# An expert layer on TensorE: the last product down of each block takes all 128 partitions instead of the tail's 48

### Which function is being tuned?

```python
for e in range(E):                                   # E = 16, I = 176, H = 256
    a = _swiglu(xt @ expert_up_w[e].T)               # up: 256 -> 2 x 176, silu(g) * u
    out = out + cw[:, e:e + 1] * (a @ expert_down_w[e].T)   # down: 176 -> 256
```

### What was edited?

The last of the five products down, low part of the tail's activation times the tail's weights, read partitions 0 to 47 of both operands. It now reads all 128 partitions of both, so that the contraction has 128 rows as in the four products before it. The columns stay 256. The helper `words` loses its argument for the number of rows. No other instruction, tile or wait is changed. With partitions 64 to 111 the product now takes in the low part of the activation times the low part of the tail's weights as well; the other added rows are zero.

```diff
-            def words(b, first, n, rows=P):
+            def words(b, first, n):
-                return W[0:rows, bass.ds(expert[b] + NSH, 1), first:first + n].rearrange("p a n -> p (a n)")
+                return W[:, bass.ds(expert[b] + NSH, 1), first:first + n].rearrange("p a n -> p (a n)")
...
                 nc.tensor.matmul(out_u, al[u % 2][:, m], words(u, UPW, H), start=False, stop=False)
-                nc.tensor.matmul(out_u, al[u % 2][0:TAIL, tl], words(u, 2 * HIW, H, TAIL), start=False,
-                                 stop=True).then_inc(y_ps, 1)
+
+                nc.tensor.matmul(out_u, al[u % 2][:, tl], words(u, 2 * HIW, H), start=False, stop=True).then_inc(y_ps, 1)
```

### What does the profiler show before the change?

The page is one execution under the profiler, slowest core; times in us unless marked ns, Lnnn a source line. Parts: engine busy times, 40 slices in busy tenths (PEclk is TensorE's granted clock), DMA queues, the critical chain, the costliest instruction groups (busy, mean ns, idle before and its releaser), DMA issues. The chain is left out here.

```text
span 704.4 us, 13734 instructions
## 1 busy us (share of the span) xinstructions
PE 625.1 (89%) x3946; PEld 410.9 (58%) x3946; DVE 506.3 (72%) x1458; ACT 380.2 (54%) x907; POOL 332.0 (47%) x541
## 2 busy tenths in 40 slices
PE   2949889999999999998997989779999999999966
PEld 2747433434334444443333767667788888888755
DVE  4999978888888687768466677856655556556458
ACT  4446347666666556547583452537745555555440
POOL 4535524535233128245578775707983343443400
PEclk9979969999999999989787989999999999999979
DMA  8239947724040404221141535647333334333187
GB/s 278 96 134 281 352 150 222 198 59 111 12 122 2 121 2 121 101 86 54 55 168 51 182 129 190 231 125 261 88 119 118 107 107 120 111 107 116 69 311 300
DMA packets 65019, 98.03 MB, mean 139 GB/s; under 512 B 12114, under 2 KB 49746, under 8 KB 64692
## 3 DMA queue, kind: packets, MB, share of 16 engines
q1 hardware_dynamic: 57796, 77.33, 35.1%
q0 software_dynamic: 6864, 19.01, 7.2%
q10 hardware_dynamic: 288, 0.82, 0.4%
HBM read 52.77 MB, written 42.14 MB: 135 GB/s over the span
## 5 line engine op out<-in xcount | busy, mean ns | idle before, releaser
L1274 ACT ACTIVATE Pr<-bank 128x512 f32<-128x512 f32 (+3 forms) x384 | 166.0, 495 | 101.5 <-PE bank L2023 97.1
L1128 POOL DMA_INDIRECT expert_rows<-Y,YIX x79 | 77.0, 974 | 112.9 <-DVE YIX L1806 83.5
L1395 DVE TENSOR_REDUCE mxA<-bank 128x1 f32<-128x128 f32 (+3 forms) x256 | 112.6, 483 | 22.8 <-PE bank L1919 22.7
L2023 PE MATMUL bank<-Qs,Ks 99*128 99x512 bf16 (+3 forms) x384 | 122.6, 346 | 5.9 <-DMA Qs<-MT 2.8
L1919 PE MATMUL bank<-Ks,Qs 96*128 96x512 bf16 (+3 forms) x384 | 123.6, 339 | 1.9 <-DVE mxA L1395 1.3
L1112 POOL TENSOR_TENSOR tick<-ident 128x1 f32<-128x1 f32 x128 | 26.7, 208 | 158.0 <-ACT Pr L1274 157.1
L1395 DVE TENSOR_REDUCE mxB<-bank 128x1 f32<-128x512 f32 x128 | 81.5, 681 | 13.6 <-PE bank L1919 13.4
L2009 PE MATMUL bank<-Pr,Vst 128*32 128x512 f32 (+3 forms) x768 | 86.4, 524 | 4.4 <-POOL Pr L1114 4.4
L2243 PE MATMUL bank<-W,xh 128*128 x316 | 85.0, 351 | 2.9 <-issue 2.9
L1079 POOL DMA_INDIRECT chosen_rows<-Hx,pos x64 | 70.0, 1094 | 26.4 <-issue 17.5
L1828 DVE TENSOR_TENSOR act_a<-bank,sg 128x176 f32<-128x176 f32 x79 | 27.0, 341 | 75.3 <-ACT sg L1321 75.3
(11 more groups left out here) (246 smaller groups left out, 1334.9 us busy)
## 6 DMA issues: line engine op xcount, KB each, us to landing
G<-chosen_rows SPq DMA_DIRECT2D x79, 132.0 KB, 2.1
Wraw<-in_wexp SPq DMA_DIRECT2D x16, 608.0 KB, 5.4
Z<-expert_rows SPq DMA_DIRECT2D x16, 512.0 KB, 10.2
qk_parts<-AP SPq DMA_DIRECT2D x16, 384.0 KB, 5.8
Qs<-qk_parts SPq DMA_DIRECT2D x16, 384.0 KB, 4.5
Ks<-qk_parts SPq DMA_DIRECT2D x8, 768.0 KB, 9.2
qk_parts<-AP SPq DMA_DIRECT2D x16, 256.0 KB, 5.6
Vst<-Vall SPq DMA_DIRECT2D x8, 512.0 KB, 9.9
```

What stands on the lines that cost most here:

```text
L1128: nc.gpsimd.indirect_dma_start(out=zd, out_offset=bass.IndirectOffsetOnAxis(ap=YIX[:, b:b + 1], axis=0), in_=Y[b % YRING], in_offset=None) ...
L1274: nc.scalar.activation(Pr[(2 * s + j // 2) % 4][:, j % 2, 0:w], ebank[p % RING][:, 0:w], ACT.Exp, scale=SCALE).then_inc(exp_done, EXP)
L1395: nc.vector.tensor_reduce(dst, mbank[u % RING][:, 0:w], AX.X, ALU.max).then_inc(m_red, 1)
L2023: nc.tensor.matmul(ebank[p % RING][:, 0:CH - q0], Ks[slot][0:NAUG, j, kt * P:(kt + 1) * P], Qs[slot][0:NAUG, qc, j, q0:CH], start=True, st ...
```

### How fast was the old version?

| what | value |
| --- | --- |
| median of 3 runs | 702.53 us (702.41 to 704.34) |
| the profiled execution, its own time | 706.15 us |
| span of its trace | 704.4 us |
| PE busy | 625.1 us (89%) |
| PEld busy (weight loads) | 410.9 us (58%) |
| VectorE, ScalarE, GpSimd busy | 506.3, 380.2, 332.0 us |
| share of the chain that ended last: L2243, L2271 | 12%, 3% |
| matmul at L2271, x79, first and last start | 478.1 to 668.5 us |

### Did it help?

New time over old: 0.9662, so faster.

With all 128 partitions in the last product down the kernel takes 679.99 us, the median of 10 runs (673.57 to 682.46), against 703.43 us for the kernel before (10 runs, 699.16 to 704.87). The ratio is 0.9662, with a 95% interval of 0.9628 to 0.9695. The profiled execution took 680.47 us, its span 678.7 us.

A forecast was written before the change was run, and what follows sets the result against it. TensorE's products were taken to set the pace of the 79 blocks. 79 x 0.40 = 31.6 us at most, less about 5 us lost early, leaves some 26.5 us: 702.5 - 26.5 = 676 us, between 669 and 689 us.

The forecast's parts named there:

- direction: Whole kernel: faster, from 702.5 to 676 us, with a chance of 0.95 of faster by over 0.3%.
- mechanism: Last product down and next products up: a weight load cannot hide behind a product of another height; about 0.40 us a block.
- price per block: TensorE's chain: 0.20 us at the 48-row product plus 0.2 us or more at six products up, together about 0.40 us.
- time lost again: Some 13 early blocks, weights still being split: GpSimd, busy 9.01 us of 10, holds them; about 5 us lost.
- The rival within the forecast: Start of the products up: excess is the block's own and stays; only half comes back, near 689 us; no separate chance.
- The rival of a lower granted clock: 190 us of blocks: denser products lower TensorE's clock a tenth, costing 19 us, about 721 us; slower end's chance 0.02.

### Why was the prediction right?

The forecast was 676 us, between 669 and 689 us; the kernel took 679.99 us. Its direction, its mechanism and its price per block held, and the time lost again was a little larger than allowed.

- **The main cause: a product of 48 rows between products of 128 rows makes TensorE wait twice, once on the way down in height and once on the way back.** The forecast took 0.40 us a block from it, 0.20 us at the short product and 0.20 us or a little more at the products up behind it. With 128 rows the short product fell from 0.31 to 0.11 us on the chain of waits and the six products up from 1.16 to 0.95 us; the undisturbed blocks went from 2.37 to 1.97 us each.
- **That it is the change of height, and not the short load, rests on the same work run in two orders.** A second 48-row product beside the first cost 0.11 us a block in the undisturbed blocks (707.81 us in all, against 704.07 us for the kernel before). The same product put elsewhere among the 128-row ones cost 0.52 us a block there (740.06 us). One rival is left: the two products side by side read the same operands, so a repeated load of one operand might be cheap by itself; it would not explain that the full-height load behind a short product comes late, too.
- **Where the heights divide.** With 64 rows instead of 48 the time stayed at 703.79 us, with 96 rows it was 680.88 us. So 48 and 64 rows behave alike and 96 rows like 128. The page "TensorEngine Tiling (Array Packing)" of the Trainium skill lists tilings of 128, 64 and 32 rows (Tiling Modes, Available Configurations) and says that changing the tiling mode drains TensorE (Key Properties). The runs agree with that and give its price here, 0.40 us for the two changes; they show that the load starts late, not what happens inside the array meanwhile. Heights of 32 rows or fewer were not tried.
- **The rival within the forecast, that the excess at the start of the products up belongs to the block's own waits and register reads, fell.** Those waits and reads were left as they were, and the 0.21 us went.
- **The rival of a lower granted clock fell, too.** In the stretch from 530 to 540 us TensorE started 78 products instead of 65 at a granted clock of 1.00, as before, and the mean granted clock over the whole span of the profiled execution was 0.947, against 0.940 before.
- **The time lost again was under-sized.** The forecast allowed 5 us of its 79 x 0.40 = 31.6 us to be lost, all in the early blocks, to GpSimd. The traces show 8.1 us lost: from the first block to the last there are 78 steps, worth 31.2 us, and 23.1 us came through. The first 12 blocks are 4.3 us of the loss, as said: they took 31.69 us before and 31.17 us after, and 31.91 us with a second 48-row product side by side, while GpSimd's round for two blocks stayed at 5.8 us. The rest had been left out. A wait of TensorE for ScalarE's copy of an output, behind a late transfer to `expert_rows`, cost 1.3 us between blocks 18 and 19. The stalls for the register loads grew: ahead of blocks 32 and 64, where TensorE reads the next 32 and 15 table entries, 1.4 and 1.0 us more went than before. A spell of a granted clock of 0.50 (1.2 GHz) cost some 1.2 us, but the kernel before has one, too, of 1.4 us, at another place. Some 0.5 us went in the last three blocks, and what is left over is rounding.

### What carries over to other kernels?

In a run of products of full height, look at the short tail: with 48 or 64 rows it cost here two late loads, 0.40 us, on top of the 0.11 us of its columns, and filling its contraction up with rows that are zero or harmless took 3.4% off the whole kernel. Where a short tile is wanted, try short tiles next to one another, and count changes of height, not tiles: a second one cost 0.11 us beside the first and 0.52 us apart from it. Read the gap as the start of a load against the start of the product before it: busy times, at 10.00 us in 10 both before and after, do not show it.

### What did the runs show of the hardware that was not expected?

A load of 96 partitions is as good as one of 128 (680.88 and 679.99 us for the kernel), and one of 64 as bad as one of 48 (703.79 and 704.07 us). The changes of height cost about the same in both directions on the chain of waits: 0.31 instead of 0.11 us at the short product, and 1.16 instead of 0.95 us at the six products behind it.

A quicker TensorE waited longer for its register loads. Where 32 table entries are read ahead of block 32, it sat idle 1.17 us in the kernel before, and 1.97 us with 128 rows:

```profile
553.43 0.58 PE L2243 MATMUL bank<-W,xh 128*128 x2 [1.17 <-issue]
```

```profile
544.24 0.58 PE L2243 MATMUL bank<-W,xh 128*128 x2 [1.97 <-issue]
```

Over the six kernels this idle time falls as a block takes longer: 1.97 and 1.96 us at 1.97 and 1.99 us a block (128 and 96 rows), 1.17 and 1.19 us at 2.37 and 2.39 us (48 and 64 rows), 1.03 us at 2.49 us (two short products side by side) and 0.61 us at 2.89 us (the two apart). Why is open.

In the kernel with 128 rows the granted clock then fell to 0.50 from 546 to 548 us; in the kernel before it stayed at 1.00 after the shorter pause at that place, and fell to 0.50 elsewhere, after an idle stretch from 507 to 508.5 us. A longer pause does not always do it: with 128 rows the clock stayed at 1.00 after the 2.68 us without a product up to 505.79 us. So what brings the clock down is not shown here.
